# Attention rounds in another order on TensorE, and other owners for the evictions of ScalarE and VectorE

## The chip, the cores and the metric

The kernel runs on one core of a Trainium2 chip. The metric is device time in microseconds (us), the median of several executions; lower is better. Engines: PE is TensorE (PEld its weight loads), DVE is VectorE, ACT is ScalarE, POOL is GpSimd, SP is SyncE, which only issues transfers here.

## What is computed

Four graph layers over 32 graphs of 256 nodes with 256 features, all in fp32. Each adds its input and normalizes:

```python
x = _layernorm(x + message_passing(x, adj, W, b))   # layer 0
x = _layernorm(x + attention(x, adj, Wq..bo))       # layer 1: 8 heads of width 32
x = _layernorm(x + graph_attention(x, adj, W, a))   # layer 2
x = _layernorm(x + attention(x, adj, Wq..bo))       # layer 3
# attention, per graph and head:
scores = where(adj == 0, -inf, q @ k.T * scale); attn = softmax(scores)
out = concat_heads(attn @ v) @ Wo.T + bo
```

The change touches the two attention layers, 1 and 3.

## The kernel before

Each engine runs a program of its own, written out by hand, and the engines meet through semaphores alone. A layer is a row of rounds; `run_layers` calls each engine's `step(g)` once for every round g from -2 to 35, the middle ones in a loop of two rounds (even and odd graph). In round g of an attention layer the softmax of graph g is under way, the projections of graph g + 1 are made, graph g + 2 is loaded and transposed, and graph g - 1 gets its last weighted sums and its output projection. So nothing plans the order: it is the order of the calls in `step`, and each engine takes its calls strictly in turn.

The letters used below for TensorE's blocks, with their lines: **P** are the products of 128 rows, 128 columns and 256 moving columns in three passes over split fp32 operands (line 265; `q`, `k`, `v` and `project_out`, 12 matmuls each, 6 per half). **T0 to T7** are the transposes of the exponentials of heads 0 to 7 (`transpose_probs`, line 958, 4 matmuls each). **X** (line 530) transposes a later graph's input and **R** (line 992) the reciprocals of the softmax sums, 4 matmuls each. **S** (`scores`, line 939) is a burst of 24 matmuls of 32 rows by 128 columns, four heads side by side; in graph 0 it is line 930, in plain fp32. **V** (`pv`, line 975) is the weighted sum of four heads, 16 matmuls of 128 rows by 32 columns, four side by side.

The order of a steady round before is q, T0, V(g-1, second half), T1, R, S(g, second half), T2, k, T3, v, T4, V(g, first half), T5, X, S(g+1, first half), T6, project_out, T7.

All eight T of a graph write the same PSUM bank, `BANK_PT` (in the last graph of a layer three of them use another). So T(h) waits until T(h-1) has been copied out to `probs_t`:

```python
bank = self.probs_bank(g, h)
...
elif h:
    pe.wait_ge(*self.copied(g, h - 1))
```

Before, VectorE copies the heads 0, 2, 4, 5 (`dve_copy`, line 1195) and ScalarE the heads 1, 3, 6, 7 (`act_copy`, line 1108). ScalarE also takes the exponentials (`exps`, line 1098, two instructions per head), evicts q (1079), v (1086) and the transposed reciprocals (1114), and makes the high part of o (1120) and of the transposed input (538). VectorE takes the masked maxima (`masked_max`, line 1185, two per head), evicts k (1172), multiplies o with the reciprocals (1206), takes the reciprocals of the sums (1200), the low part of the transposed input (543), the residual sum (1233) and the statistics (573, 582). GpSimd splits q and k into high and low parts (849, 854), makes the low part of o (862) and normalizes (604).

Of the kernel before, what the change touches and what calls it, by code (L numbers as in the profile page):

```python
# [34 lines left out]
DVE_COPIES, ACT_COPIES = (0, 2, 4, 5), (1, 3, 6, 7)  # L35
# [78 lines left out]
def graph_layers_kernel(nc, x, adj, L0_W, L0_b, L1_Wq, L1_bq, L1_Wk, L1_bk, L1_Wv, L1_bv, L1_Wo, L1_bo,  # L114
# [3 lines left out]
    with ctx:  # L118
# [657 lines left out]
        class Attention(Layer):  # L776
# [10 lines left out]
            def __init__(self, L):  # L787
# [4 lines left out]
                                     "copied_by_dve", "copied_by_act",  # L792
# [10 lines left out]
                def copied(g, h):  # L803

                    if h in DVE_COPIES:
                        return self.s["copied_by_dve"], g.count(H // 2, DVE_COPIES.index(h) + 1)
                    return self.s["copied_by_act"], g.count(H // 2, ACT_COPIES.index(h) + 1)
# [75 lines left out]
            def tensor(self, pe):  # L883
# [9 lines left out]
                def q(g):  # L893
                    pe.wait_ge(S["xt_high"], g.count(1, 1))
                    pe.wait_ge(S["xt_low"], g.count(1, 1))
                    project_t(W["q"], BANK_X, 0)
                    project_t(W["q"], BANK_X, 1).then_inc(S["q_ps"], 1)
# [8 lines left out]
                def v(g):  # L906
                    pe.wait_ge(S["q_ready"], g.count(1, 1))
                    if g.has(-2):
                        pe.wait_ge(S["recip_t_ready"], g.count(1, -1))
                    for nt in range(NT):  # L910
                        last = three_pass(ps[:, BANK_X, nt * D:(nt + 1) * D],
                                          [([xt[p][:, kt, nt * P:(nt + 1) * P] for p in (0, 1)],
                                            [W["v"][p][:, kt, :] for p in (0, 1)]) for kt in range(DT)])
                    last.then_inc(S["v_ps"], 1)
# [48 lines left out]
                def pv(g, ot):  # L963
# [6 lines left out]
                    pe.wait_ge(*self.copied(g, DVE_COPIES[2 * ot + 1]))  # L970
                    pe.wait_ge(*self.copied(g, ACT_COPIES[2 * ot + 1]))
# [39 lines left out]
                def step(g):  # L1011
# [8 lines left out]
                    if after and not g.is_number(0):  # L1020
                        q(g + 1)
                    if now:
                        transpose_probs(g, 0)
                    if g.is_number(0):
                        q(g + 1)
# [12 lines left out]
                    if now:  # L1038
                        transpose_probs(g, 3)
                    if after:  # L1040
                        v(g + 1)
# [4 lines left out]
                    if g.is_number(-1):  # L1046
                        scores(g + 1, 0)
# [4 lines left out]
                    if after and not g.is_number(-1):  # L1052
                        scores(g + 1, 0)
# [9 lines left out]
                    if g.is_number(B):  # L1063
                        busy(9 if self.L == 1 else 14, BANK_PT)
                    if g.has(-1):
                        project_out(g + -1, 0)
                        project_out(g + -1, 1)
# [4 lines left out]
            def scalar(self, act):  # L1072
                S = self.s

                def q_copy(g):
                    act.wait_ge(S["q_ps"], g.count(1, 1))
                    wait(act, S["qk_parts"], g.count(4, -10))
                    for ot in range(DT):
                        last = nc.scalar.activation(q_sb[:, g.par, ot, :], ps[:, BANK_X, ot * N:(ot + 1) * N],
                                                    ACT.Identity, bias=bias_q[self.L][:, ot:ot + 1])  # L1080
                    last.then_inc(S["q_ready"], 1)

                def v_copy(g):
                    act.wait_ge(S["v_ps"], g.count(1, 1))
                    wait(act, S["pv_done"], g.count(2, -2))
                    nc.scalar.activation(v_sb[:, g.par, :, :],
                                         ps[:, BANK_X, :].rearrange("p (t d) -> p t d", t=NT), ACT.Copy
                                         ).then_inc(S["v_ready"], 1)
# [14 lines left out]
                def act_copy(g, h):  # L1103
                    act.wait_ge(S["pt_ps"], g.count(H, h + 1))
                    wait(act, S["pv_done"], g.count(2, h // HG - 1))
                    if g.is_number(0):
                        self.all_used_before(act, h)
                    nc.scalar.activation(probs_t[:, h, :], ps[:, self.probs_bank(g, h), :], ACT.Copy  # L1108
                                         ).then_inc(S["copied_by_act"], 1)
# [12 lines left out]
                def step(g):  # L1122
# [7 lines left out]
                    if after and not g.is_number(0):  # L1130
                        q_copy(g + 1)
# [4 lines left out]
                    if g.is_number(0):  # L1136
                        q_copy(g + 1)
                    if now:
                        act_copy(g, 1)
                    if before:  # L1140
                        recip_t_copy(g + -1)
                    if now:
                        exps(g, 3)
                        exps(g, 4)
                    if before:
                        o_high(g + -1)
                    if now:
                        act_copy(g, 3)
                        exps(g, 5)
                    if after:  # L1150
# [455 lines left out]
```

## Time and profile before

| | |
|---|---|
| median of 3 runs | 1295.22 us (1295.17 to 1295.64) |
| profiled execution, its own time | 1295.32 us |
| its span, first to last instruction | 1293.5 us |
| mean granted TensorE clock | 0.998 |
| busy PE, DVE, ACT, POOL | 1263.2, 1049.1, 1056.4, 821.9 us |

Busy time of PE is the union of pipelined matmuls, so it says that matmuls follow each other, not that the array is at its peak. In a timeline row the first number is the start, the second the length of a merged run of equal instructions; the distance from one row's start to the next row's start is what a block costs, since ends overlap. An entry in brackets says how long the engine had been idle and who ended that.

### The profile page before, as it was taken

How to read it: one execution, taken by the hardware profiler on the slowest of the kernel's cores; microseconds unless marked ns; L12 is line 12 of the kernel's file. 1: busy time of each engine (PE TensorE's matmuls, PEld its weight loads, DVE VectorE, ACT ScalarE, POOL GpSimd, SP SyncE). 2: the span in 40 equal slices, each digit the busy share in tenths (PEclk: the TensorE clock that was granted, in tenths of full speed). 3: DMA queues.
4: the chain of work that ended last, by engine and by line, in shares of the span. 5: the costliest groups of instructions: out<-in, count | busy, mean ns of one | idle time of the engine just before them, and what ended most of it. 6: DMA issues, size and time to landing. Idle time of an engine off the chain costs nothing.

```text
span 1293.5 us, 42260 instructions
## 1 busy us (share of the span) xinstructions
PE 1263.2 (98%) x12875; PEld 1092.2 (84%) x12875; DVE 1049.1 (81%) x3844; ACT 1056.4 (82%) x3184; POOL 821.9 (64%) x1160
## 2 busy tenths in 40 slices
PE   7999999999999999999999999999999999999997
PEld 6888888888888888888788888888888888888885
DVE  5888878888888888888789999788888888888886
ACT  3544479999999999999778777799999999999985
POOL 3665556777677777777533333567777777777774
PEclk9999999999999999999999999999999999999999
DMA  6333310001100010000122222101100011001100
GB/s 177 101 103 114 106 74 34 35 34 41 41 32 32 38 40 35 32 32 35 50 99 97 105 105 90 50 26 43 42 33 32 32 41 41 32 32 41 41 18 34
DMA packets 50753, 71.94 MB, mean 56 GB/s; under 512 B 6000, under 2 KB 26096, under 8 KB 50672
## 3 DMA queue, kind: packets, MB, share of 16 engines
q1 hardware_dynamic: 50672, 70.93, 15.4%
q8 instruction: 42, 0.69, 0.2%
q14 instruction: 39, 0.32, 0.1%
HBM read 12.20 MB, written 8.39 MB: 16 GB/s over the span
## 4 chain that ended last, share of the span: by engine, by line
PE 85%; DVE 8%; issue 3%; DMA 1%; ACT 1%; DVEq 1%; POOL 1%; SPq 0%; POOLq 0%; ACTq 0%
PE ps L265 39%; PE ps L958 20%; PE ps L975 10%; PE ps L939 9%; PE ps L530 3%; PE ps L992 2%; DVE probs L1456 1%; DVE stats L573 1%; DVE probs_t L1467 1%; DVE probs_t L1513 1%; PE ps L1374 1%; DMA x_in<-in_x 1%; ACT probs L1098 0%; DVE mean_var L582 0%; POOL y_out L604 0%
## 5 line engine op out<-in xcount | busy, mean ns | idle before, releaser
L1098 ACT ACTIVATE probs<-probs,neg_max 128x256 f32<-128x256 f32 x1024 | 509.5, 501 | 40.2 <-DVE neg_max L1185 40.2
L1185 DVE CUSTOM_DVE_ANT_0 probs<-ps,mask 128x256 f32<-128x256 f32 x1024 | 384.9, 418 | 102.0 <-PE ps L939 96.7
L958 PE MATMUL ps<-ident,probs 128*128 128x128 f32 x2048 | 321.7, 280 | 7.3 <-ACT probs_t L1108 3.1
L958 PEld LDWEIGHTS ps<-ident,probs 128*128 128x128 f32 x2048 | 226.1, 141 | 79.1 <-DVE probs_t L1195 36.2
L1195 DVE COPY probs_t<-ps 128x512 f32<-128x512 f32 x256 | 176.6, 690 | 56.5 <-PE ps L958 56.3
L591 POOL TENSOR_SCALAR var_eps<-mean_var 128x2 f32<-128x2 f32 x126 | 24.1, 191 | 290.1 <-DVE mean_var L582 290.0
L1098 ACT ACTIVATION_READ_ACCUMULATOR probs<-probs,neg_max 128x1 f32 x1024 | 195.6, 191 | 0.0
L1108 ACT ACTIVATE probs_t<-ps 128x512 f32<-128x512 f32 x256 | 151.9, 593 | 31.5 <-PE ps L958 31.3
L604 POOL TENSOR_SCALAR y_out<-y_sb,mean_var,rstd 128x256 f32<-128x256 f32 x122 | 148.4, 1220 | 0.3 <-POOL rstd L596 0.2
L975 PE MATMUL ps<-probs_t,v_sb 128*32 128x256 f32 x2048 | 137.9, 387 | 1.8 <-ACT probs_t L1108 1.8
L839 POOL TENSOR_SCALAR recip_rep<-recip,defined 128x256 f32<-128x256 f32 x128 | 59.6, 476 | 74.5 <-DVE recip L1200 74.3
L596 POOL TENSOR_TENSOR rstd<-var_eps,minus_half 128x2 f32<-128x2 f32 x126 | 89.6, 712 | 11.0 <-POOL var_eps L591 0.5
L975 PEld LDWEIGHTS ps<-probs_t,v_sb 128*32 128x32 f32 x2048 | 54.0, 109 | 45.4 <-issue 23.8
L638 POOL TENSOR_TENSOR x_res<-x_in,bias_o 128x256 f32 (+1 forms) x128 | 91.0, 731 | 0.0
L854 POOL TENSOR_TENSOR q_l<-q_sb,q_h 128x512 fp32r<-128x512 f32 x62 | 80.1, 1292 | 11.6 <-POOL q_h L849 11.6
L538 ACT ACTIVATE xt_h<-ps 128x512 fp32r<-128x512 f32 x96 | 57.3, 597 | 36.7 <-PE ps L530 30.9
L854 POOL TENSOR_TENSOR k_l<-k_sb,k_h 128x512 fp32r<-128x512 f32 x62 | 79.6, 1285 | 11.4 <-POOL k_h L849 11.4
L1185 DVE DVE_READ_ACCUMULATOR2_ANT neg_max<- 128x1 f32 x1024 | 84.8, 83 | 0.0
L939 PE MATMUL ps<-k_h,q_h 32*128 32x256 f32 x992 | 84.5, 328 | 0.0
L530 PE MATMUL ps<-ident,x_in 128*128 128x128 f32 x512 | 77.2, 273 | 7.2 <-DMA x_in<-in_x 4.4
L862 POOL TENSOR_TENSOR o_t_l<-o_t,o_t_h 128x512 fp32r<-128x512 f32 x62 | 79.3, 1280 | 4.6 <-ACT o_t_h L1120 4.6
L543 DVE TENSOR_TENSOR xt_l<-ps,xt_h 128x512 fp32r<-128x512 f32 x96 | 65.7, 684 | 9.8 <-ACT xt_h L538 9.7
(199 smaller groups left out, 3813.1 us busy)
## 6 DMA issues: line engine op xcount, KB each, us to landing
x_res<-y_out SPq DMA_DIRECT2D x96, 256.0 KB, 2.3
x_in<-x_res SPq DMA_DIRECT2D x96, 256.0 KB, 2.3
x_in<-in_x SPq DMA_DIRECT2D x32, 256.0 KB, 2.8
out_y<-y_out SPq DMA_DIRECT2D x32, 256.0 KB, 2.1
x_res<-in_L_gnn_W SPq DMA_DIRECT2D x3, 256.0 KB, 3.2
x_res<-in_L_gnn_Wq SPq DMA_DIRECT2D x2, 256.0 KB, 4.4
x_res<-in_L_gnn_Wk SPq DMA_DIRECT2D x2, 256.0 KB, 4.8
x_res<-in_L_gnn_Wv SPq DMA_DIRECT2D x2, 256.0 KB, 5.2
```

The source lines that it names most:

```text
L265: last = nc.tensor.matmul(pe_out, st[a], mv[b], start=(i == 0), stop=(i == n - 1))
L530: last = nc.tensor.transpose(ps[:, BANK_X, dt * N + nt * P:dt * N + (nt + 1) * P], x_in[:, g.par, nt * D + dt * P:nt * D + (dt + 1) * P], ...
L604: last = nc.gpsimd.tensor_scalar(y_out[:, g.par, nt * D:(nt + 1) * D], self.y(g)[:, nt, :], self.moments(g)[0][:, nt, 0:1], self.moments(g ...
L638: last = nc.gpsimd.tensor_tensor(self.x_of(g, slice(nt, nt + 1)), x_in[:, g.par, s], const[nt], ALU.add)
L854: nc.gpsimd.tensor_tensor(parts[LOW][:].rearrange("p t n -> p (t n)"), whole.rearrange("p t n -> p (t n)"), parts[HIGH][:].bitcast(F32).re ...
L939: last = nc.tensor.matmul(ps[:, BANK_S + a, qt * N:(qt + 1) * N], q_parts[b][head, ot, qt * P:(qt + 1) * P], k_parts[c][head, ot, :], star ...
L958: last = nc.tensor.transpose(ps[:, bank, kt * N + qt * P:kt * N + (qt + 1) * P], probs[:, h, qt, kt * P:(kt + 1) * P], ident[:])
L975: last = nc.tensor.matmul(ps[a * DH:(a + 1) * DH, BANK_O, ot * N:(ot + 1) * N], v_sb[:, g.par, kt, h * DH:(h + 1) * DH], probs_t[:, h, kt ...
L1098: last = nc.scalar.activation(probs[:, h, qt, :], probs[:, h, qt, :], ACT.Exp, bias=neg_max[:, g.par, j:j + 1], scale=-1.0, accum_out=sums ...
L1108: nc.scalar.activation(probs_t[:, h, :], ps[:, self.probs_bank(g, h), :], ACT.Copy).then_inc(S["copied_by_act"], 1)
L1185: last = nc.vector.tensor_tensor_reduce(probs[:, h, qt, :], ps[:, BANK_S + h % HG, qt * N:(qt + 1) * N], mask[:, qt, :], -SCALE, HIGHEST, ...
L1195: nc.vector.tensor_copy(probs_t[:, h, :], ps[:, self.probs_bank(g, h), :]).then_inc(S["copied_by_dve"], 1)
```

## The change

TensorE's order becomes q, T0, S(g, second half), T1, first half of k, R, T2, second half of k, V(g-1, second half), T3, v, T4, V(g, first half), S(g+1, first half), T5, X, first half of project_out, T6, second half of project_out, T7. ScalarE copies all eight heads and keeps exponentials and the high part of the transposed input; VectorE evicts q, v and the transposed reciprocals and makes the high part of o (in the round after the last graph, ScalarE still does these last two). The counts of instructions and their sizes stay; four copies per graph change from VectorE to ScalarE, and five instructions per graph the other way. One semaphore counts all copies in place of two.

```diff
@@ tensor: step(g)
                     if after and not g.is_number(0):
-                        q(g + 1)
+                        q(g + 1, 0)
+                        q(g + 1, 1)
                     if now:
                         transpose_probs(g, 0)
...
+                    if now:
+                        scores(g, 1)
+                        transpose_probs(g, 1)
+                    if after:
+                        k(g + 1, 0)
+                    if before:
+                        transpose_recip(g + -1)
+                    if now:
+                        transpose_probs(g, 2)
+                    if after:
+                        k(g + 1, 1)
                     if before:
                         pv(g + -1, 1)
                     if now:
-                        transpose_probs(g, 1)
-                    if before:
-                        transpose_recip(g + -1)
-                    if now:
-                        scores(g, 1)
-                        transpose_probs(g, 2)
-                    if after:
-                        k(g + 1, 0)
-                        k(g + 1, 1)
-                    if now:
                         transpose_probs(g, 3)
...
                         transpose_probs(g, 4)
                         pv(g, 0)
+                    if after:
+                        scores(g + 1, 0)
+                    if now:
                         transpose_probs(g, 5)
...
                         self.pe_transpose_x(pe, g + 2)
-                    if after and not g.is_number(-1):
-                        scores(g + 1, 0)
+                    if g.has(-1) and now:
+                        project_out(g + -1, 0)
                     if now:
                         transpose_probs(g, 6)
...
                     if g.has(-1):
-                        project_out(g + -1, 0)
                         project_out(g + -1, 1)
                     if now and not g.is_number(B - 1):
                         transpose_probs(g, 7)
@@ scalar: step(g), after exps(g, 1)
+                        act_copy(g, 0)
...
                         exps(g, 2)
                         act_copy(g, 1)
+                        exps(g, 3)
+                        act_copy(g, 2)
+                        exps(g, 4)
+                        act_copy(g, 3)
+                        exps(g, 5)
...
                         exps(g, 6)
+                        act_copy(g, 4)
+                        exps(g, 7)
+                        act_copy(g, 5)
                     if g.has(2):
                         self.act_xt_high(act, g + 2, S["v_ps"])
                     if now:
-                        exps(g, 7)
                         act_copy(g, 6)
@@ vector: new functions, in place of dve_copy
+                def q_copy(g):
+                    dve.wait_ge(S["q_ps"], g.count(1, 1))
...
+                    for ot in range(DT):
+                        last = nc.vector.tensor_scalar(q_sb[:, g.par, ot, :], ps[:, BANK_X, ot * N:(ot + 1) * N],
+                                                       bias_q[self.L][:, ot:ot + 1], None, ALU.add)
+                def v_copy(g):
...
+                    nc.vector.tensor_copy(v_sb[:, g.par, :, :],
+                                          ps[:, BANK_X, :].rearrange("p (t d) -> p t d", t=NT)
+                def recip_t_copy(g):
...
+                    nc.vector.tensor_copy(recip_t[:].rearrange("p t n -> p (t n)"), ps[:, BANK_X, :]
+                def o_high(g):
...
+                    nc.vector.tensor_copy(o_parts[HIGH][:], o_t[:]).then_inc(S["o_high"], 1)
```

Left out of the diff: `q` and `v` get an argument for their halves, `pv` waits for one count in place of two, and VectorE's new `step`, whose order in a steady round is masked maxima of heads 2 and 3, `y_sum` and statistics of g - 2, `q_copy`, masked maximum 4, `recip_t_copy`, 5, `k_copy`, `normalize_o`, 6, 7, `o_high`, `v_copy`, maximum 0 of g + 1, `recip_sums`, maximum 1 of g + 1, low part of the input of g + 2. ScalarE's new `step` has no q, v, reciprocal or o instruction left in the steady rounds.

## Rows read from the trace of the kernel before

**Rows 1.** Busy time by stretch, 350 to 510 us: PE, PEld, DVE, ACT, POOL, clock.

```profile
350.00:510.00 160.00, 160.00 (x1852) 136.86 (x1852) 131.40 (x508) 145.98 (x463) 117.79 (x143) 1.00 0.09 36
```

**Rows 2.** Who waited for whom, 350 to 510 us: total, times, longest.

```profile
DVE probs L1185 <- PE ps L939: 16.9, 22, 0.9
...
DVE probs_t L1195 <- PE ps L958: 9.7, 22, 0.7
```

**Rows 3.** Timeline of PE, one steady round: start, length, instructions.

```profile
400.60 0.36 PE L265 MATMUL ps<-w1v_h,xt_h 128*128 128x256 f32 x1
...
402.12 0.60 PE L958 MATMUL ps<-ident,probs 128*128 128x128 f32 x4
402.65 1.07 PE L975 MATMUL ps<-probs_t,v_sb 128*32 128x256 f32 x16
403.65 0.66 PE L958 MATMUL ps<-ident,probs 128*128 128x128 f32 x4
404.15 0.60 PE L530 MATMUL ps<-ident,x_in 128*128 128x128 f32 x4
404.68 0.39 PE L939 MATMUL ps<-k_h,q_h 32*128 32x256 f32 x4
404.90 0.28 PE L939 MATMUL ps<-k_l,q_h 32*128 32x256 f32 x4
...
405.59 0.65 PE L958 MATMUL ps<-ident,probs 128*128 128x128 f32 x4
406.00 0.36 PE L265 MATMUL ps<-w1o_h,o_t_h 128*128 128x256 f32 x1
406.21 0.28 PE L265 MATMUL ps<-w1o_l,o_t_h 128*128 128x256 f32 x1
...
407.38 0.28 PE L265 MATMUL ps<-w1o_h,o_t_l 128*128 128x256 f32 x1
407.50 0.60 PE L958 MATMUL ps<-ident,probs 128*128 128x128 f32 x4
407.85 0.36 PE L265 MATMUL ps<-xt_h,w1q_h 128*128 128x256 f32 x1
...
415.13 0.36 PE L265 MATMUL ps<-w1v_h,xt_h 128*128 128x256 f32 x1
```

**Rows 4.** Timeline of PE where a product ends ahead of a burst, graph 0.

```profile
173.46 0.28 PE L265 MATMUL ps<-w1v_h,xt_l 128*128 128x256 f32 x1
173.66 1.15 PE L930 MATMUL ps<-k_sb,q_sb 32*128 32x256 f32 x16
```

**Rows 5.** Timeline of PE, end of layer 1: T7 of graph 30, T0 of 31.

```profile
625.00 0.60 PE L958 MATMUL ps<-ident,probs 128*128 128x128 f32 x4
626.38 0.63 PE L958 MATMUL ps<-ident,probs 128*128 128x128 f32 x4 [0.78 <-ACT probs_t L1108]
```

**Rows 6.** Timeline of ACT: the copy of a T7, steady, and at the end of layer 1.

```profile
408.22 0.60 ACT L1108 ACTIVATE probs_t<-ps 128x512 f32<-128x512 f32 x1 [0.26 <-PE ps L958]
...
625.63 0.60 ACT L1108 ACTIVATE probs_t<-ps 128x512 f32<-128x512 f32 x1 [0.27 <-PE ps L958]
```

**Rows 7.** Groups by line and shape, 400 to 560 us: count, busy, mean ns, idle.

```profile
L1098 ACT ACTIVATE probs<-probs,neg_max 128x256 f32<-128x256 f32 x177 | 88.1, 501 | 6.9 <-DVE neg_max L1185 6.9
L1185 DVE CUSTOM_DVE_ANT_0 probs<-ps,mask 128x256 f32<-128x256 f32 x176 | 66.2, 418 | 17.0 <-PE ps L939 17.0
...
L1195 DVE COPY probs_t<-ps 128x512 f32<-128x512 f32 x44 | 30.4, 690 | 9.7 <-PE ps L958 9.7
...
L1108 ACT ACTIVATE probs_t<-ps 128x512 f32<-128x512 f32 x44 | 26.1, 594 | 5.1 <-PE ps L958 5.1
L975 PE MATMUL ps<-probs_t,v_sb 128*32 128x256 f32 x352 | 23.6, 385 | 0.0
...
L1172 DVE TENSOR_SCALAR k_sb<-ps,bias_k 128x256 f32<-128x256 f32 x22 | 9.6, 477 | 0.0
```

**Rows 8.** Timeline of POOL: the last part of k ahead of a burst.

```profile
402.45 1.29 POOL L854 TENSOR_TENSOR k_l<-k_sb,k_h 128x512 fp32r<-128x512 f32 x1 [0.18 <-POOL k_h L849]
```

More of the change, by code:

```diff
@@ L891, in project_t, with q @@
                                         [xt[p][:, kt, :] for p in (0, 1)]) for kt in range(DT)])
[L893 to L897, printed above, removed]
+                def q(g, ot):
+                    if ot == 0:
+                        pe.wait_ge(S["xt_high"], g.count(1, 1))
+                        pe.wait_ge(S["xt_low"], g.count(1, 1))
+                    last = project_t(W["q"], BANK_X, ot)
+                    if ot == DT - 1:
+                        last.then_inc(S["q_ps"], 1)
                 def k(g, ot):
@@ L904, in k, with v @@
                         last.then_inc(S["k_ps"], 1)
[L906 to L914, printed above, removed]
+                def v(g, nt):
+                    if nt == 0:
+                        pe.wait_ge(S["q_ready"], g.count(1, 1))
+                        if g.has(-2):
+                            pe.wait_ge(S["recip_t_ready"], g.count(1, -1))
+                    last = three_pass(ps[:, BANK_X, nt * D:(nt + 1) * D],
+                                      [([xt[p][:, kt, nt * P:(nt + 1) * P] for p in (0, 1)],
+                                        [W["v"][p][:, kt, :] for p in (0, 1)]) for kt in range(DT)])
+                    if nt == NT - 1:
+                        last.then_inc(S["v_ps"], 1)
                 def scores(g, ot):
@@ L1073, in scalar @@
                 S = self.s
[L1075 to L1088, printed above, removed]
                 def exps(g, h):
@@ L1256, in step @@
                         return
+                    if now:
+                        masked_max(g, 2)
+                        masked_max(g, 3)
                     if g.has(-2):
                         y_sum(g + -2)
-                    if now:
-                        masked_max(g, 2)
-                        dve_copy(g, 0)
-                        masked_max(g, 3)
-                    if g.has(-2):
                         self.dve_stats(dve, g + -2)
+                    if after:
+                        q_copy(g + 1)
                     if now:
                         masked_max(g, 4)
-                        dve_copy(g, 2)
                     if before:
-                        normalize_o(g + -1)
+                        recip_t_copy(g + -1)
+                    if now:
+                        masked_max(g, 5)
                     if after:
@@ L1273, in step @@
                         layers[self.L - 1].dve_stats(dve, Graph(B // 2 - 1, 1))
+                    if before:
+                        normalize_o(g + -1)
                     if now:
-                        masked_max(g, 5)
                         masked_max(g, 6)
-                        dve_copy(g, 4)
                         masked_max(g, 7)
-                        dve_copy(g, 5)
-                    if after and not g.is_number(-1):
+                    if before:
+                        o_high(g + -1)
+                    if after:
+                        v_copy(g + 1)
                         masked_max(g + 1, 0)
-                    if g.is_number(-1):
-                        masked_max(g + 1, 0)
+                    if now:
+                        recip_sums(g)
+                    if after:
                         masked_max(g + 1, 1)
@@ L1286, in step @@
                         self.dve_xt_low(dve, g + 2)
-                    if after and not g.is_number(-1):
-                        masked_max(g + 1, 1)
-                    if now:
-                        recip_sums(g)
                 return step
```

57 lines of the change are left out of this document (22 added, 35 removed).

## The prediction, made before the changed kernel ran

> **What bounds the kernel now.** I read the busy times by stretch first. From 350 to 510 us, eleven rounds of the first attention layer, PE is busy for the whole stretch at the full granted clock, ACT for 91% and DVE for 82% [rows 1]. Then the waits of that stretch: those of VectorE on products and transposes (16.9 and 9.7 us) stand there, and a wait of PE's matmuls does not appear in the view [rows 2]. So in these rounds the time is the sum of what PE's blocks cost, and the next view is PE's timeline. One round is there from one v block to the next, 415.13 - 400.60 = 14.53 us [rows 3]. Whatever is off PE costs nothing until PE waits for it, and whatever makes PE wait costs its full length in each of some 60 rounds.
>
> The same rows show what a seam between blocks costs. A T between products takes 0.35 us to the next product (407.50 to 407.85), and the product block behind it then takes 1.50 (406.00 to 407.50) where its spacing, (407.38 - 406.21) / 10 = 0.117, would give 1.41. So such a T costs 0.44 in all, and the product hands over to it at its ordinary spacing (407.38 to 407.50) [rows 3]. Bursts are dearer: a T or X ahead of V or S takes 0.53 (402.12, 404.15) instead of 0.44, and a T after one takes 0.50 ahead of X (403.65) and 0.41 ahead of a product (405.59, with the product's 0.09 again): 0.06 more. V to T is 1.00 us, S to T 0.91 [rows 3].
>
> **The change on PE: the seams.** Before, T4 to the first product is T4 0.53, V 1.00, T5 0.50, X 0.53, S 0.91, T6 0.41 and 0.09 in the product: 3.97 us. After, the same blocks are T4 0.53, V 1.00, S 0.91, T5 0.50, then X 0.35 and T6 0.35 ahead of products with 0.09 each: 3.82. V directly ahead of S is in no row. I take its two halves from rows that are there, V's 1.00 up to the next block of another shape, and S's first group, 0.22 to the next one (404.68 to 404.90) [rows 3]. That saves **0.15 us a round**. The nearest row for a product ahead of a burst is 173.46 to 173.66, 0.20 at a spacing of 0.12, so 0.08 [rows 4]; V behind k instead of T0 gains 0.09 - 0.08 = 0.01, taken as nothing. S behind T0 instead of R has the same neighbours in kind. Cutting k and project_out in halves with a T between costs nothing: a T between products is 0.44 wherever it stands. V then S occurs in rounds 0 to 30 of two layers: 62 x 0.15 = **9.3 us less**. The ends of this: a seam as dear as both old ones together saves nothing (0.15 worse), and a free one saves more (below, first rival).
>
> The Trainium skill says in "TensorEngine Tiling (Array Packing)", section Tiling Modes, that changing the tiling mode drains the engine. By that rule each round goes from eight changes of mode to seven, so one drain goes and not two; the 0.53 and 0.50 against 0.44 agree with it.
>
> **The change on PE: the one bank of the transposes.** T(h) may not start before the copy of T(h-1) has ended. Rows show this loop where nothing else covers it: T7 of graph 30 starts at 625.00, its four matmuls end at 625.60, the copy runs from 625.63 to 626.23, the next T starts at 626.38 [rows 5, 6]. So T to T needs 1.38 us at the least with ScalarE's copy, and that T block is 0.63 long instead of 0.60. In the steady round the copy starts later: T7's end is 407.50 + 0.60 = 408.10, its copy starts at 408.22, 0.12 after it instead of 0.03, with ScalarE idle [rows 3, 6]; that makes 1.47.
>
> What stands between two T in the new order: T0 to T1 has 0.53 + S 0.91 = 1.44. T1 to T2 has 0.41 + half of k + R 0.44; half a block is 0.21 + 5 x 0.117 = 0.80, so 1.65. T5 to T6 is 0.50 + X 0.35 + 0.80 = 1.65. T2 to T3, T3 to T4, T4 to T5 and T7 to T0 are all over 1.8. But **T6 to T7 has 0.35 + half of project_out 0.80 = 1.15**, where a whole block stood before (406.00 to 407.50). PE then waits 1.38 - 1.15 = 0.23 to 1.47 - 1.15 = 0.32 us at T7, and 0.03 more for the T itself. I take 0.30, the middle, since both starts of the copy are in the rows. Nothing behind T7 on PE's queue can go ahead: q of the next round, T0 and all the rest stand behind it. Rounds 1 to 30 of two layers: 60 x 0.30 = **18.0 us more**. T1 lies between its two bounds (1.44 against 1.38 and 1.47): at most 0.03 a round, 1.8 us, not counted, since today's T0, V, T1 with VectorE's longer copy (0.690 against 0.594 [rows 7]) has 1.53 and shows no wait.
>
> **The engines off PE.** VectorE loses four copies of 0.690 and gets two parts of q at the price of k's (0.477 each), v and reciprocals at the copies' price, and the high part of o, from SBUF, in no row; its bounds are zero and 0.690, I take the upper. That is 0.95 + 1.38 + 0.69 - 2.76 = 0.26 us more a round, against idle time of (16.9 + 9.7) / 11 = 2.4 us a round [rows 2, 7]. ScalarE gives five evictions away and gets four copies of 0.594, so it is a little freer: 16 exponentials of 0.501 and 9 of 0.594 are 13.4 of 14.5 us, before their overlaps [rows 7]. The copy behind T6 finds it idle: only the transposed input's high part stands ahead of it, and X is a half block and more earlier. Late is S(g+1): k goes from PE by VectorE to GpSimd, whose last part ends at 402.45 + 1.29 = 403.74, 0.94 ahead of S at 404.68 [rows 3, 8]. From k's last product to S there were T3 0.35, v 1.52, T4 0.53, V 1.00, T5 0.50, X 0.53 = 4.43; there will be V 1.08, T3 0.41, v 1.52, T4 0.53, V 1.00 = 4.54. VectorE may now stand in a masked maximum (two of 0.418) when k is done: 0.84, still within 0.94. So this costs nothing, but only just. Late too is project_out: its o comes from V(g-1), which now ends four blocks later in the round. From that V's end there are T3 0.41, v 1.52, T4 0.53, V 1.00, S 0.91, T5 0.50, X 0.35 = 5.22 us; the chain is the product with the reciprocals (at the copies' 0.690), two masked maxima (1.67), the high part (0.69) and GpSimd's low part (at k's 1.29): 4.34. If VectorE had one more operation of 0.9 in that chain, PE would wait for it.
>
> Head and tail of a layer: in the first round v's eviction now stands behind statistics on VectorE, and in the last round, which has no products to cover the copies, ScalarE gets four copies and gives two evictions away while VectorE comes free. Each end moves some tenths, with opposite signs. I put 0 for it, 1 us either way.
>
> **The sum.** Against the profiled execution (span 1293.5, 1295.32 in all, 0.10 over the median of the runs): 1295.3 - 9.3 + 18.0 = 1304.0; I write **1303.7**, the median plus 8.5.
>
> **Rivals.** *The seam is nearly free (faster).* If V and S, both of narrow shape, follow each other without emptying the array, V's exit goes (its last matmuls of 0.385 start near 402.65 + 1.07 - 0.385 = 403.33, T at 403.65, 0.32 later against 0.12 behind a product) and S's first 0.22 shrinks towards 0.12 [rows 3, 7]. That saves 0.20 + 0.10 more at most, 62 x 0.45 = 27.9 against 18.0: about 1285 to 1290. It decides from 18.0 / 62 = 0.29 saved per seam. Against it: all entries and exits of bursts in the rows pay, at either side.
>
> *ScalarE alone falls behind (slower still).* With eight copies in strict order between exponentials, the copy of T0 must start within some 0.1 us of T0's end or T1 waits too, and T7's wait comes back a round later. ScalarE has 1 us or so to spare per round; if one more T waits 0.2 to 0.3 us a round, 60 x 0.25 = 15 more: 1312 to 1321. For it: the 13.4 of 14.5 us; against it: every T but T1 and T7 has 0.18 us or more to spare. The Trainium skill, in "TensorEngine Tiling (Array Packing)", section Performance Considerations (PSUM Bottleneck), advises to use both ScalarE and VectorE for PSUM evacuation, which speaks for this case; in rows 6 the two engines never copy at once from this bank.
>
> *The wait at T7 is half hidden (no change).* If the copy's start and the next T's start close up by 0.15 us in the stream of products, 60 x 0.15 = 9.0 against 9.3: 1293 to 1297. Against it: rows 5 and 6 have the loop in the open.
>
> **How the numbers follow.** Forecast 0.61, with a range of its own of 1299 to 1308 (wait 0.25 to 0.33, so 15.0 to 19.8; seam saving 0.12 to 0.18, so 7.4 to 11.2); ScalarE behind 0.13; seam free 0.15; half hidden 0.11, of which 0.09 within 0.2% (2.6 us, about what a measurement of this kernel can tell from no change) and 0.02 below it. Faster 0.17, same 0.09, slower 0.74. The range reaches to the free seam's slower half and the first part of ScalarE's case: 1288 to 1312.
>
> **What would show it.** In the changed trace PE's T7 has a wait on ScalarE's copy (line of `act_copy`) of 0.2 to 0.35 us in nearly every steady round, and T6 to T7 is 1.38 to 1.50; the round is 14.6 to 14.75 instead of 14.53; V's start to S's start is 1.00. I am wrong if T6 to T7 is near 1.15, if V to S is under 0.9, or if PE waits at T1, T2 or S for ScalarE, VectorE or GpSimd.

## The result, and the profile after

The changed kernel takes **1308.04 us**, the median of four runs (1307.48 to 1308.63), against 1295.43 for the kernel before measured beside it (1295.17 to 1295.71): a ratio of 1.0097, 95% interval 1.0080 to 1.0115. So it is slower by 12.6 us. The forecast was 8.5 slower, at 1303.7; its wide range, 1288 to 1312, holds the result, and its narrow one, 1299 to 1308, ends at it. The profiled execution took 1308.18 us, with a span of 1306.4 (before 1293.5).

The busy times of the same stretch as [rows 1], in the same columns, and the longest wait of it as in [rows 2], in the changed kernel:

```profile
350.00:510.00 160.00, 159.37 (x1822) 136.13 (x1815) 132.09 (x512) 137.90 (x444) 116.48 (x143) 1.00 0.09 36
```

```profile
ACT probs_t L1098 <- PE ps L958: 22.1, 44, 0.7
```

PE is still busy for 159.37 of 160 us at the full granted clock, ScalarE has 8 us less to do and waits 22.1 us for transposes, VectorE has 0.7 more. By shares of busy time nothing got worse. The view that shows the loss is again PE's timeline, one round and the start of the next, to be laid beside [rows 3] (T is line 958 here too, V 974, S 939, X 529, P 264):

```profile
406.98 0.60 PE L958 MATMUL ps<-ident,probs 128*128 128x128 f32 x4
407.50 1.07 PE L974 MATMUL ps<-probs_t,v_sb 128*32 128x256 f32 x16
408.50 0.39 PE L939 MATMUL ps<-k_h,q_h 32*128 32x256 f32 x4
...
409.42 0.65 PE L958 MATMUL ps<-ident,probs 128*128 128x128 f32 x4
409.91 0.60 PE L529 MATMUL ps<-ident,x_in 128*128 128x128 f32 x4
410.27 0.36 PE L264 MATMUL ps<-w1o_h,o_t_h 128*128 128x256 f32 x1
...
411.07 0.60 PE L958 MATMUL ps<-ident,probs 128*128 128x128 f32 x4
...
412.45 0.63 PE L958 MATMUL ps<-ident,probs 128*128 128x128 f32 x4
413.05 0.35 PE L264 MATMUL ps<-xt_h,w1q_h 128*128 128x256 f32 x1
...
414.56 0.60 PE L958 MATMUL ps<-ident,probs 128*128 128x128 f32 x4
...
416.02 0.64 PE L958 MATMUL ps<-ident,probs 128*128 128x128 f32 x4
...
427.30 0.63 PE L958 MATMUL ps<-ident,probs 128*128 128x128 f32 x4
427.69 0.36 PE L264 MATMUL ps<-xt_h,w1q_h 128*128 128x256 f32 x1
```

Three things are to be seen. V to S is 407.50 to 408.50, 1.00 us, with no row between: the new seam. T6 to T7 is 411.07 to 412.45, 1.38, although only half of the output products, 0.80, stands between: the wait. And T7 to q is 413.05 - 412.45 = 0.60 in this round, but 427.69 - 427.30 = 0.39 in the next, and 0.35 before [rows 3]. That third thing was not in the prediction.

The copy that T7 waits for, ScalarE's of head 6, which answers to [rows 6]:

```profile
411.71 0.60 ACT L1098 ACTIVATE probs_t<-ps 128x512 f32<-128x512 f32 x1 [0.51 <-PE ps L958]
```

T6's matmuls end at 411.07 + 0.60 = 411.67; the copy starts 0.04 later, on an idle ScalarE, ends at 412.31, and T7 starts 0.14 behind it. That is the loop of [rows 5], with the prompt start of the copy and not with the 0.12 that [rows 6] show in a steady round of the kernel before.

**Where the 12.9 us of the spans lie.** From the first R of an attention layer (graph 0's) to its 31st there are 30 rounds. In layer 1 of the kernel before and, second, of the changed one:

```profile
193.49 0.60 PE L992 MATMUL ps<-ident,recip_rep 128*128 128x128 f32 x4
...
628.43 0.60 PE L992 MATMUL ps<-ident,recip_rep 128*128 128x128 f32 x4
```

```profile
196.49 0.60 PE L991 MATMUL ps<-ident,recip_rep 128*128 128x128 f32 x4
...
636.56 0.60 PE L991 MATMUL ps<-ident,recip_rep 128*128 128x128 f32 x4
```

That is 434.94 before and 440.07 after; layer 3 gives 434.93 and 440.18. So the **60 rounds** take 869.9 us before and 880.3 after: 10.4 of the 12.9. I give this number for every run below, because it leaves out the start and the ends, which differ between executions. Of the remaining 2.5 us, 1.4 lie ahead of layer 1, in code that the change does not touch: the first product of layer 1 starts at 169.20 before and at 170.61 in the changed kernel. In the after profile PE has part of one early stretch at the lower level of its clock, 1.2 GHz, behind a wait of 3.65 us for a transfer; before's has not, behind the same wait of 3.49. The seventh number is the granted clock:

```profile
18.00:24.00 6.00, 6.00 (x31) 5.17 (x30) 1.65 (x3) 1.68 (x3) 2.42 (x4) 0.78 0.94 305
```

```profile
18.00:24.00 6.00, 5.47 (x34) 4.70 (x33) 2.82 (x6) 1.77 (x4) 1.60 (x3) 1.00 0.99 291
```

(Changed kernel first.) The profile of r3b below, whose code there is the kernel before's, has 0.72 in this stretch, and its layer 1 starts at 171.30. So the stretch does not need the change; how often the timed runs have it is not shown. The last 1.1 us are heads and tails of the two layers: from layer 1's first product to its first R it is 1.6 more, from its 31st R to the first R of layer 3 0.4 more, and from the 31st R of layer 3 to the end 0.9 less.

### The profile page after: what moved, and what is told of

The parts are those of the page before. It is cut to its first block, busy times and chain, and to the rows that moved or that the text cites. A ratio compares the mean times of both kernels' runs of the same rounds, so it can differ in the third digit from the quotient of the medians.

```text
span 1306.4 us, 41978 instructions
## 1 busy us (share of the span) xinstructions
PE 1273.2 (97%) x12875; PEld 1098.8 (84%) x12875; DVE 1058.8 (81%) x3904; ACT 1027.1 (79%) x3124; POOL 824.2 (63%) x1160
## 4 chain that ended last, share of the span: by engine, by line
PE 87%; DVE 7%; issue 3%; ACT 2%; DVEq 1%; DMA 0%; POOL 0%; POOLq 0%; SPq 0%
PE ps L264 40%; PE ps L958 20%; PE ps L974 10%; PE ps L939 9%; PE ps L529 4%; PE ps L991 2%; PE ps L1376 2%; DVE probs L1458 1%; DVE stats L572 1%; DVE probs_t L1469 1%; DVE probs_t L1515 1%; ACT probs L1088 1%; ACT probs_t L1098 1%; PE ps L256 0%; PE ps L345 0%
## 5 line engine op out<-in xcount | busy, mean ns | idle before, releaser
L1169 DVE CUSTOM_DVE_ANT_0 probs<-ps,mask 128x256 f32<-128x256 f32 x1024 | 377.6, 416 | 105.8 <-PE ps L939 98.1
L1098 ACT ACTIVATE probs_t<-ps 128x512 f32<-128x512 f32 x512 | 303.3, 592 | 123.9 <-PE ps L958 123.7
L846 POOL TENSOR_SCALAR k_h<-k_sb 128x512 fp32r<-128x512 f32 x62 | 38.4, 619 | 94.9 <-DVE k_sb L1156 94.9
L939 PEld LDWEIGHTS ps<-k_h,q_h 32*128 32x128 f32 x992 | 48.1, 183 | 35.9 <-issue 35.1
L1192 DVE COPY recip_t<-ps 128x512 f32<-128x512 f32 x62 | 43.0, 693 | 43.3 <-PE ps L991 43.2
```

The lines of the kernel that those rows point to most:

```text
L939: last = nc.tensor.matmul(ps[:, BANK_S + a, qt * N:(qt + 1) * N], q_parts[b][head, ot, qt * P:(qt + 1) * P], k_parts[c][head, ot, :], star ...
L1169: last = nc.vector.tensor_tensor_reduce(probs[:, h, qt, :], ps[:, BANK_S + h % HG, qt * N:(qt + 1) * N], mask[:, qt, :], -SCALE, HIGHEST, ...
```

## The experiments

Twelve kernels, in three groups. A letter names a theory within one expectation and says nothing of the same letter in an earlier group. The table gives them all: time, ratio to the kernel before measured beside it, and the 60 rounds of the profile.

| run | median us | ratio, 95% | 60 rounds us |
|---|---|---|---|
| kernel before | 1295.4, 1296.3, 1295.1 | | 869.9 |
| changed kernel | 1308.0 | 1.0080 to 1.0115 | 880.3 |
| r1 output products 4 and 8 | 1298.9 | 1.0017 to 1.0038 | 870.5 |
| r2 seam undone | 1340.0 | 1.0332 to 1.0367 | 911.6 |
| r3 rounds written out | 1305.1 | 1.0056 to 1.0090 | 876.0 |
| r4 second half in the old order | 1342.3 | 1.0344 to 1.0379 | 914.8 |
| r5 short copy | 1290.8 | 0.9954 to 0.9979 | 863.3 |
| r6 = r4, copies between | 1318.7 | 1.0151 to 1.0185 | 891.8 |
| r7 loop boundary behind q | 1303.8 | 1.0038 to 1.0071 | 876.0 |
| r8 = r1 and r7 | 1295.7 | 0.9986 to 1.0006 | 866.4 |
| r9 = r8, two pairs | 1295.9 | 0.9986 to 1.0005 | 867.2 |
| r10 = r6, xt_l earlier | 1307.5 | 1.0077 to 1.0110 | 882.5 |
| r12 = r10, first pair | 1321.5 | 1.0187 to 1.0221 | 893.9 |
| r3b before, written out | 1295.9 | 0.9997 to 1.0016 | 869.9 |

### The wait at T7

**r1: the output products cut 4 and 8 instead of 6 and 6.** T6 then stands two products earlier, T7 where it was.

```diff
                     if g.has(-1) and now:
-                        project_out(g + -1, 0)
+                        project_out(g + -1, 0, 4)
...
                     if g.has(-1):
-                        project_out(g + -1, 1)
+                        project_out(g + -1, 4, 12)
```

> Only change to the changed kernel: project_out is cut after 4 of its 12 products instead of after 6, so 8 products stand between T6 and T7. Theory A (T7 waits for the copy of T6, since both use one bank; the wait also lays the loop's branch bare): T6 to T7 is then covered (0.35 + 0.21 + 7 x 0.117 = 1.38), so the 60 waits of 0.23 (13.8 us) and the 22 branches of 0.22 (4.8 us) go: 1308.0 - 18.6 = 1289 us, up to 1293 if T6 now waits a little, and so faster than the kernel before. Rival B (ScalarE with all eight copies is the bound, the order is innocent): ScalarE's work and order are the same, so 1306 to 1308.

Measured 1298.9, 9.1 less than the changed kernel, and 6 to 10 more than the theory of the wait gave. PE's timeline of this run, T5, T6, T7 and q:

```profile
407.21 0.66 PE L958 MATMUL ps<-ident,probs 128*128 128x128 f32 x4
...
408.65 0.63 PE L958 MATMUL ps<-ident,probs 128*128 128x128 f32 x4
...
410.06 0.62 PE L958 MATMUL ps<-ident,probs 128*128 128x128 f32 x4
410.66 0.36 PE L264 MATMUL ps<-xt_h,w1q_h 128*128 128x256 f32 x1
```

T5 to T6 is 1.44 and T6 to T7 1.41, together 2.85 against 412.45 - 409.42 = 3.03 in the changed kernel. So the wait is nearly gone, and it was one for the work between two T. Nearly: both T start only just when the copy lets them, and T7 to q is still 0.60 in every second round of the loop. These two make up most of the miss. The 0.60 is 4.1 us of it: r8, below, differs from this run in the place of the loop's turn alone and has 866.4 for the 60 rounds, against 870.5. And r8's rounds are still 14.48, against 14.41 in r5, next, whose copy is short: about 4 for the two T.

**r5: ScalarE's copy of head 6 is 64 columns instead of 512.** It leaves out the other 448 columns of that head's transposed exponentials and takes the suspected cost itself away.

```diff
-                    nc.scalar.activation(probs_t[:, h, :], ps[:, self.probs_bank(g, h), :], ACT.Copy
+                    n = 64 if h == 6 and not g.is_number(0) else NT * N
+                    nc.scalar.activation(probs_t[:, h, 0:n], ps[:, self.probs_bank(g, h), 0:n], ACT.Copy
                                          ).then_inc(S["pt_copied"], 1)
```

> The changed kernel with ScalarE's copy of head 6 cut to 64 of its 512 columns from the second graph on (it leaves out the rest of that head's transposed probabilities). Theory A (T7 waits for that copy and for nothing else): T6 to T7 1.15 in place of 1.38, 1308.0 - 60 x 0.225 = 1294.5, and TensorE's sequencer has its lead at the branch again, 22 x 0.2 less: 1290 (1288.5 to 1292). Theory A without the lead: 1294 to 1296. Rival B (T7 waits for something else, as its exponentials): 1306 to 1309.

Measured 1290.8, where the theory of the wait put it with the branch of the next section hidden. PE's timeline, T7 of one round, T6, T7 and q of the next, and T7 of the one behind it:

```profile
394.26 0.60 PE L958 MATMUL ps<-ident,probs 128*128 128x128 f32 x4
...
407.51 0.60 PE L958 MATMUL ps<-ident,probs 128*128 128x128 f32 x4
...
408.67 0.60 PE L958 MATMUL ps<-ident,probs 128*128 128x128 f32 x4
409.12 0.35 PE L264 MATMUL ps<-xt_h,w1q_h 128*128 128x256 f32 x1
...
423.15 0.60 PE L958 MATMUL ps<-ident,probs 128*128 128x128 f32 x4
```

T6 to T7 is 1.16, the 1.15 that the blocks alone give, and T7 to q 0.45 in this round (0.36 in the next). So T7 waits for the copy and for nothing else, and without the wait the changed order beats the kernel before by 4.3 us (ratio 0.9954 to 0.9979). Its use is to price the seam: a round is 408.67 - 394.26 = 14.41 here, and 423.15 - 408.67 = 14.48 where the loop turns, against 14.53 before [rows 3].

### The 0.60 behind T7

T7 to q is long in every second round of the middle ones, and the loop turns every two rounds with its branch at this place. It is so in 20 places, ten in each layer, as a loop of eleven turns jumps back ten times. The theory: PE's sequencer, which hands the engine its instructions and can be ahead of it as long as nothing waits, has no lead behind T7's wait, so the branch's time shows. The profile lists no branches, so that a lead is what is lost is inferred.

**r3: the middle rounds of the attention layers written out, no loop.**

```diff
-HEADS = [14, 6, 6, 6]
+HEADS = [14, 28, 6, 28]
```

> Only change to the changed kernel: in both attention layers all rounds are written out, the loop of 11 turns is gone. Theory A: T7's waits stay (0.23 us), but q behind T7 no longer starts 0.22 us late in every second round: 22 x 0.22 = 4.8 us less, 1303 us. Rival D (q is late in every second round since its input's low part comes late from VectorE, not since a branch stands there): 1307 to 1309, with q late in the same places.

Measured 1305.1, 3.0 less. T7 to q is 0.38 in every round, and the 60 rounds lose 4.3 us; but the layer between the attention layers, whose code is the same, takes 1.2 us more (from the 31st R of layer 1 to the first of layer 3 it is 207.9 instead of 206.7). That lies at ten places of that layer, as many as its loop has jumps back: PE idles 0.43 to 0.45 there ahead of the layer's weighted sum, in the changed kernel 0.30. In r3b below it is the same. The cause is open.

**r7: the loop kept, its boundary on PE moved behind q.** PE's order of instructions is unchanged.

```diff
-                    if after and not g.is_number(0):
+                    if g.is_number(-1):
                         q(g + 1, 0)
                         q(g + 1, 1)
...
                     if now and not g.is_number(B - 1):
                         transpose_probs(g, 7)
+                    if now and g.has(2):
+                        q(g + 2, 0)
+                        q(g + 2, 1)
```

> The changed kernel, with the loop's boundary on TensorE moved behind q: the order of TensorE's instructions is the same, only the branch stands between q and T0 in place of T7 and q. Theory D (the branch costs 0.2 us in each of 22 turns, since the sequencer has no lead behind the wait at T7; behind q's 12 products it has one): T7 to q 0.38 in every round, 1308.0 - 22 x 0.20 = 1303.6 (1302.5 to 1304.5), without the 1.2 that writing the loops out cost in the layer between. Theory E (the branch costs its 0.2 wherever it stands): 1307 to 1309, with the 0.2 at q to T0.

Measured 1303.8, as if written out without the price of that. PE's timeline, T7 and q of two rounds that follow each other:

```profile
412.37 0.63 PE L958 MATMUL ps<-ident,probs 128*128 128x128 f32 x4
412.75 0.36 PE L264 MATMUL ps<-xt_h,w1q_h 128*128 128x256 f32 x1
...
427.01 0.63 PE L958 MATMUL ps<-ident,probs 128*128 128x128 f32 x4
427.39 0.36 PE L264 MATMUL ps<-xt_h,w1q_h 128*128 128x256 f32 x1
```

0.38 in both, and T6 to T7 is 412.37 - 410.99 = 1.38 as in the changed kernel. So the turn cost 4.3 us at 20 places, 0.21 each, and twelve products ahead of it hide it. The Trainium skill puts a compare-and-branch at about 108 ns ("Advanced Engine Details and Errata", Sequencer and Instruction Queues); by that figure 20 turns would be some 2.2 us, an estimate; here they were 4.3, with whatever else happens at a turn, which no run separates.

**r3b: the kernel before, its rounds written out**, the same edit, as control.

> The kernel before with the rounds of its attention layers written out, as control of the branch: theory D (there T7 waits for nothing, and the branch lies under the sequencer's lead): nothing gained in the attention layers, and the 1.2 lost in the layer between: 1295 to 1298. Theory E (writing out gains its 3 to 4 in any kernel): 1291 to 1293.

Measured 1295.9, ratio 0.9997 to 1.0016, and 869.9 us for the 60 rounds, as with the loop: where T7 waits for nothing, the same branch at the same place costs nothing.

That the lead decides fits one more number, how long ahead of T7 the copy that releases it has ended. In the changed kernel it is 0.14, and T7 to q is longer by 0.22 at a turn. In r5 and in the kernel before, ScalarE's copy of head 6:

```profile
408.14 0.22 ACT L1099 ACTIVATE probs_t<-ps 128x64 f32<-128x64 f32 x1 [0.51 <-PE ps L958]
```

```profile
406.36 0.60 ACT L1108 ACTIVATE probs_t<-ps 128x512 f32<-128x512 f32 x1
```

In r5 it ends at 408.36, 0.31 ahead of T7, and the turn shows with 0.09. Before, it ends at 406.96, 0.54 ahead of T7 at 407.50 [rows 3], and the turn shows with nothing. In r10 and r12, below, it ends 0.60 ahead or more, and there too the turn shows with nothing.

**r8: r1 and r7 together.**

> The run with output products cut 4 and 8 (1298.9), with the loop's boundary on TensorE behind q as well. Theory D: 1298.9 - 22 x 0.20 = 1294.5 (1293.5 to 1295.5), a round of 14.47 throughout. Theory E: 1298 to 1300.

Measured 1295.7, ratio 0.9986 to 1.0006, 1.2 over the forecast (the kernel before was 0.9 higher beside it than beside r1). That is 0.2 over the range of theory D, but the round is 14.48 throughout, as expected there. This is the best version that computes everything, and it equals the kernel before: its 60 rounds are 3.5 us shorter, which the time does not show. Whether they are lost again in starts and ends that differ between executions or in the change's own heads and tails stays open.

### Undoing one part

**r2: the pair taken apart again**, S behind T5.

```diff
                         transpose_probs(g, 4)
                         pv(g, 0)
+                    if now:
+                        transpose_probs(g, 5)
                     if after:
                         scores(g + 1, 0)
-                    if now:
-                        transpose_probs(g, 5)
```

> Only change to the changed kernel: S(g+1) stands behind T5 again, not next to V. Theory A (one drain less between V and S saves 0.15 us a round): 62 x 0.15 = 9.3 us more, 1317 us, with T7's waits as they are. Rival C (V next to S saves nothing, the burst's weights and the drain cost the same): 1307 to 1309.

Measured 1340.0: 32 more than the changed kernel, where the dearest theory had 9. Both failed. PE's timeline, V and T5, and ScalarE's copy of head 4:

```profile
414.38 1.07 PE L974 MATMUL ps<-probs_t,v_sb 128*32 128x256 f32 x16
415.79 0.63 PE L958 MATMUL ps<-ident,probs 128*128 128x128 f32 x4 [0.34 <-ACT probs_t L1098]
```

```profile
415.07 0.58 ACT L1098 ACTIVATE probs_t<-ps 128x512 f32<-128x512 f32 x1
```

V to T5 is 1.41 instead of 1.00. ScalarE's new order copies head 4 behind the exponentials of head 6; with V and S both ahead of T5 that is in time, with V alone it isn't. The pair and ScalarE's order lean on each other. This wait is 60 x 0.41 = 24.6 of the 31.3 us by which the 60 rounds are longer than the changed kernel's; the 6.7 that are left, 0.11 a round, are close to the 0.12 that r5 gives for the seam.

**r4: the whole second half of the round in the old order** (V, T5, X, S, T6, all output products, T7), with the new owners.

> The changed kernel with the order of the kernel before from T5 on (T5, X, S, T6, whole project_out, T7), but with the new first half of the round and the new owners of the evictions. Theory A: no wait at T7 (13.8 + 4.8 less) and no seam (9.3 more): 1308.0 - 9.3 = 1298.7, between 1294 and 1300, within 0.4% of the kernel before. Rival B (the new owners cost the time): 1306 to 1308.

Measured 1342.3, and again both theories failed. V to T5 is 1.41 as in r2, and a second wait appears, T7 to q, 0.79 in place of 0.35:

```profile
406.85 0.60 PE L958 MATMUL ps<-ident,probs 128*128 128x128 f32 x4
407.64 0.36 PE L264 MATMUL ps<-xt_h,w1q_h 128*128 128x256 f32 x1 [0.19 <-DVE xt_l L542]
```

**r6: r4, with the copies between the exponentials.**

```diff
                     if now:
+                        act_copy(g, 4)
                         exps(g, 6)
-                        act_copy(g, 4)
+                        act_copy(g, 5)
                         exps(g, 7)
-                        act_copy(g, 5)
```

> The run with the second half in the old order (1342.3), with one thing changed: ScalarE copies head 4 ahead of the exponentials of head 6 and head 5 ahead of those of head 7 (4, e6, 5, e7 in place of e6, 4, e7, 5). In 1342.3 the weighted sum is followed by T5 after 1.41 us in place of the 1.00 of the kernel before, and T7's q starts 0.79 in place of 0.36 behind it, 0.84 a round in all, about 47 of 62 rounds' 52. Theory L (T5's 0.41 is head 4's copy behind two exponentials; q's 0.43 is the scores' maxima ahead of VectorE's xt_l): T5 at 1.00 again, q as late as before, 1342.3 - 60 x 0.41 = 1317 (1314 to 1321). Theory M (both come from ScalarE's order): 1342.3 - 60 x 0.84 = 1292 (1290 to 1297). Theory N (the copy's place does nothing, T5 is late for another reason): 1338 to 1344.

Measured 1318.7, on theory L: V to T5 is 1.01, so the copy's place was the cause there, and q stays late by itself, behind VectorE's low part of the transposed input (xt_l).

```profile
411.23 1.07 PE L974 MATMUL ps<-probs_t,v_sb 128*32 128x256 f32 x16
412.24 0.66 PE L958 MATMUL ps<-ident,probs 128*128 128x128 f32 x4
...
416.08 0.60 PE L958 MATMUL ps<-ident,probs 128*128 128x128 f32 x4
416.87 0.35 PE L264 MATMUL ps<-xt_h,w1q_h 128*128 128x256 f32 x1 [0.19 <-DVE xt_l L542]
```

**r10: r6, with VectorE's xt_l ahead of the maximum of head 1.**

```diff
                     if now:
                         recip_sums(g)
+                    if g.has(2) and not g.is_number(-1):
+                        self.dve_xt_low(dve, g + 2)
                     if after:
                         masked_max(g + 1, 1)
-                    if g.has(2):
+                    if g.is_number(-1):
                         self.dve_xt_low(dve, g + 2)
```

> The run with the copies of heads 4 and 5 ahead of the exponentials of heads 6 and 7 (1318.7; second half in the old order, new owners), with VectorE's xt_l ahead of the maximum of head 1, as in the kernel before. Theory L (q stood 0.79 behind T7 for xt_l alone, and with both orders right the new owners cost and save nothing): 1318.7 - 60 x 0.43 = 1293 (1291 to 1297), T7 to q 0.36, a round of 14.5 to 14.55. Rival K (the new owners cost by themselves; some other wait takes the 0.43's place): 1303 to 1318.

Measured 1307.5, on the rival's side. q's wait is gone (T7 to q 0.36), but R, which overwrites the bank of q, now waits for VectorE's eviction of q, in PE's timeline and in VectorE's:

```profile
416.30 0.36 PE L264 MATMUL ps<-xt_h,w1k_h 128*128 128x256 f32 x1
...
417.42 0.65 PE L991 MATMUL ps<-ident,recip_rep 128*128 128x128 f32 x4 [0.16 <-DVE q_sb L1177]
```

```profile
411.90 0.63 DVE L542 TENSOR_TENSOR xt_l<-ps,xt_h 128x512 fp32r<-128x512 f32 x1
...
416.41 0.88 DVE L1177 TENSOR_SCALAR q_sb<-ps,bias_q 128x256 f32<-128x256 f32 x2
```

From k's first product to R is 1.12 here (0.88 to 1.12 over the rounds), against 0.80 or 0.81 in r1 and r8. VectorE works without a gap over 0.18 us from the one row to the other (six maxima, the residual sum, the statistics). Shortly ahead of them, up to 411.04, it had idled 2.45 us for the scores, which stand two blocks later in this order than in the changed kernel's. So the eviction of q, given to VectorE, is late in this order: the owners and the order of the blocks are one decision, and I did not find out what the new owners cost alone.

### Looking for a version that keeps both gains

**r9: r8, and the other V and S made neighbours too** (T0, V, S, T1, four products of k, R, T2, eight of k, T3).

> As the run with 4 and 8 and the boundary behind q, and the second weighted sum and the second scores put next to each other too: T0, V, S, T1, four products of k, reciprocals, T2, eight products of k, T3. Theory P (every weighted sum with scores behind it saves its 0.15, and T1 to T3 stay at the 1.40 a copy needs): 1294.5 - 60 x 0.15 = 1285.5 (1284 to 1289), round 14.32. Theory Q (the second scores, 1.0 later in the round, make VectorE's maxima and k's parts late, 0.2 to 0.6 a round): 1297 to 1322.

Measured 1295.9, no gain over r8, and between the two theories. T2 and T3 are now as tight as T6 and T7 were:

```profile
415.53 0.63 PE L963 MATMUL ps<-ident,probs 128*128 128x128 f32 x4
...
416.99 0.63 PE L963 MATMUL ps<-ident,probs 128*128 128x128 f32 x4
```

T2 to T3 is 1.46 where T and eight products make 0.35 + 0.21 + 7 x 0.117 = 1.38, and the copy between them ends at 416.26 + 0.58 = 416.84, 0.15 ahead of T3. So T0 to the first product of v is 5.72, only 0.03 less than in r8, and 0.04 are lost at the other S (V to S 1.00 to 1.07). That takes the seam's gain.

**r12: r10, and that pair with room around every T** (five products of k and R, seven of k and two of v, ten of v). The run before it in the list that the expectation speaks of is r10.

> As the run before it in this list, with one pair of weighted sums and scores put next to each other where the transposes around have room: T0, V, S, T1, five products of k and the reciprocals, T2, seven of k and two of v, T3, ten of v, T4, V, T5, X, S, T6, all output products, T7. Every T starts 1.4 or more behind the last one. Theory P (the pair is worth 0.15 a round, and what took it back in the changed kernel and in the run with two pairs was that three T came to stand closer than 1.4): 0.15 x 60 = 9 below the run before it in this list, 1284 to 1287 if that one is at 1293 to 1296, round 14.37. Rival Q (scores 1.0 later make VectorE's maxima or k's parts late): no gain, or slower than it.

Measured 1321.5, 14 more than r10. Every T does stand 1.4 or more from the last, V to S is 1.00; but X waits for VectorE's eviction of v, whose bank it takes, in PE's timeline and in VectorE's:

```profile
411.93 0.66 PE L966 MATMUL ps<-ident,probs 128*128 128x128 f32 x4
412.93 0.66 PE L529 MATMUL ps<-ident,x_in 128*128 128x128 f32 x4 [0.35 <-DVE v_sb L1196]
```

```profile
412.20 0.68 DVE L1196 COPY v_sb<-ps 128x512 f32<-128x512 f32 x1
```

T5 to X is 1.00 (0.92 to 1.12 over the rounds) instead of 0.50. The rival had the time, but not this wait. The eviction stands behind k's, o's normalization, four maxima and o's high part on VectorE. Whether another order of VectorE would free it was not tried.

## Why the prediction was right, and where its steps missed

The direction, the place and the mechanism of the two terms came out; of the sum one term was too large and one was missing. A steady round, from one T7 to the next, is 14.53 us before; 14.64 in the changed kernel, or 14.85 where the loop turns; 14.64 throughout in r7; and 14.41 in r5, or 14.48 at a turn. So the wait is 14.64 - 14.41 = 0.23 a round, the seam 14.41 - 14.53 = -0.12, and a turn 0.21. For the 60 rounds, two of which are shorter ends of a layer: r7 less r5 without its turns (20 x 0.07 = 1.5) is the wait, 876.0 - 861.8 = **14.2**; r5 without its turns less the kernel before is the seam, 861.8 - 869.9 = **-8.1**; the changed kernel less r7 is the branch, **4.3**. Together 10.4. The forecast's two terms give 18.0 - 9.3 = 8.7 for the same thing, and that the two come so close is partly luck: what was too much at T7 and what was missing at the branch nearly cancel, 14.2 + 4.3 = 18.5 against 18.0.

- **The seam.** Forecast -9.3, or 0.15 a round; measured -8.1, or 0.12 in a steady round. V to S is 1.00, as taken from V's and S's halves, and neither the dear nor the free end of the bounds came. The first rival is out: it needed a V to S under 0.9.
- **The rule on modes.** The Trainium skill says that a change of the tiling mode drains the engine ("TensorEngine Tiling (Array Packing)", Tiling Modes). V to S here still shows V's full 1.00, as towards any block, so the change from one narrow mode to another is paid as well; what is saved is that one change of two goes.
- **The wait at T7.** Forecast 18.0, measured 14.2. The working from [rows 5] was right, 1.38 against 1.15; the step that failed is the mean of 0.23 and 0.32. The late start of the copy, 0.12 in [rows 6], did not come: it starts 0.04 behind T6 in every round. Nor is 0.12 the steady start in the kernel before. T7 and its copy one round after that of [rows 6]:

```profile
422.03 0.60 PE L958 MATMUL ps<-ident,probs 128*128 128x128 f32 x4
```

```profile
422.66 0.60 ACT L1108 ACTIVATE probs_t<-ps 128x512 f32<-128x512 f32 x1 [0.27 <-PE ps L958]
```

  That is 0.03 behind T7's end at 422.63. Of 58 rounds there 22 have 0.12, every second one of the looped rounds, and 36 have 0.04; in r3b, written out, all 58 have 0.04. So the late start goes with the loop's turn, and one round alone had been read. To the wait comes 0.02 at T7 to q (0.38 against 0.36). The third rival, a wait half hidden, is out: all of the 0.23 shows.
- **Missing: the branch.** 4.3 us. The prediction asked what stands behind T7 on PE's queue and named q and T0, but not that a loop's turn stands there too and that its cost was covered only as long as PE did not wait ahead of it. The rounds with a turn, 14.85, also lie outside the 14.6 to 14.75 that the prediction gave as its sign.
- **T1, S and the output products.** Next to no wait, as forecast. T0 to T1 is 416.02 - 414.56 = 1.46 against 1.44, inside the 0.03 allowed. GpSimd's last parts, answering to [rows 8], of k and of o:

```profile
406.18 1.29 POOL L851 TENSOR_TENSOR k_l<-k_sb,k_h 128x512 fp32r<-128x512 f32 x1 [0.18 <-POOL k_h L846]
407.94 1.29 POOL L859 TENSOR_TENSOR o_t_l<-o_t,o_t_h 128x512 fp32r<-128x512 f32 x1 [0.46 <-DVE o_t_h L1198]
```

  They end 1.03 ahead of S (408.50) and 1.04 ahead of the first output product (410.27). The prediction had S come "only just" in time, with 0.94 for up to 0.84 of a maximum ahead; that was too cautious. What is tight lies elsewhere: in r2, r4, r6, r10 and r12, each with other neighbours for some block, PE waits for copies, for xt_l and for the evictions of q and v.
- **ScalarE falls behind (second rival).** Not in the changed kernel: ScalarE waited 22.1 us of 160 for transposes. But r2 shows how near it was, 0.41 at T5, once S no longer covered the copy. That the two engines never copy at once from the bank, which the prediction read in [rows 6], is not to be seen there, as these rows are ScalarE's alone; it follows from the order in which each T waits for the copy before it.
- **The ends.** 0 within 1 us was forecast for heads and tails, 1.1 came. The 1.4 at the start were in no term; they do not need the change, as said.

## What to carry to other kernels

Where several blocks go through one buffer, the sum of the block costs is a forecast only if every distance between two users of the buffer stays over the loop of write, copy and next write (here 1.38 us); list these distances for the new order before the savings. A new wait costs more than its length when a loop's turn or another piece of control stands behind it, probably because the lead that hid that is gone; put the turn behind a long block that waits for nothing. And an order of several engines that was tuned together can't be undone by halves: an experiment that takes one part back measures the waits of the mixture, not that part.

## What the runs showed of the hardware

A turn of PE's loop costs nothing behind matmuls that wait for nothing (r3b, and r7 with q ahead of it) and 0.21 us right behind a wait (4.3 us at 20 places). In between, with the copy of r5 done 0.31 us ahead of T7 instead of 0.14, T7 to q grows by 0.09. A change between the two narrow shapes, V to S, takes V's full 1.00 us. Written-out rounds slowed a layer whose code was the same by 0.13 us at each of ten places (r3); the cause is open.
